# Six constant loads at the start of a fused attention layer: one semaphore shared in turn, or one semaphore each

## What was changed

Each of the six constant loads goes on a chain of its own (`w1`, `wg`, `w2`, `w3`, `lr`, `lx`, in this order). VectorE and TensorE wait for all six chains where they waited for one count. The six chains are later used by other loads, whose counts now begin one load higher; on chain `w1` they begin five loads lower.

```diff
-        for (nm, dst, src) in (("mk", mk_sb[:, :], mk_h[:, :]),
-                               ("id", id_sb[:, :], id_h[:, :]),
-                               ("bq", bq_sb[:, :], bq_h[:, :]),
-                               ("bv", bv_sb[:, :], bv_h[:, :]),
-                               ("bo", bo_sb[:, :], bo_h[:, :]),
-                               ("i4", ind4_sb[:, :], i4_h[:, :])):
-            dma("sync", "w1", (lambda d, s: (lambda e: e.dma_start(d, s)))(dst, src))
-        ld_const = cnt["w1"]
-
-        wait("vector", "w1", ld_const)
+        const_chains = ("w1", "wg", "w2", "w3", "lr", "lx")
+        ld_pairs = []
+        for ci, (nm, dst, src) in enumerate((("mk", mk_sb[:, :], mk_h[:, :]),
+                                             ("id", id_sb[:, :], id_h[:, :]),
+                                             ("bq", bq_sb[:, :], bq_h[:, :]),
+                                             ("bv", bv_sb[:, :], bv_h[:, :]),
+                                             ("bo", bo_sb[:, :], bo_h[:, :]),
+                                             ("i4", ind4_sb[:, :], i4_h[:, :]))):
+            ch = const_chains[ci]
+            dma("sync", ch, (lambda d, s: (lambda e: e.dma_start(d, s)))(dst, src))
+            ld_pairs.append((ch, cnt[ch]))
+
+        for (ch, v0) in ld_pairs:
+            wait("vector", ch, v0)
...
-        wait("vector", "w1", ld_const)
+        for (ch, v0) in ld_pairs:
+            wait("vector", ch, v0)
...
                         wait("tensor", "v", evt[("wtern", c)])
-                        wait("tensor", "w1", ld_const)
+                        for (ch0, v0) in ld_pairs:
+                            wait("tensor", ch0, v0)
```

## The computation

```python
xn  = layernorm(x)                         # x: (2, 16384, 1024)
q   = xn @ w_q + b_q ; k = xn @ w_k + b_k ; v = xn @ w_v + b_v
# 16 heads of 64; each token sees itself and 3 neighbours on either side
attn = softmax(q . k_window / 8)           # 7 scores, invalid neighbours at -inf
att  = (attn @ v_window) @ w_o + b_o
s    = max(mean(|w|), 1e-5)                # ternary feed-forward weight
ffn  = xn @ (clip(round(w / s), -1, 1) * s).T
out  = x + att + ffn
```

## Where the time went without the edit

| what | before |
|---|---|
| time, median of 2 runs | 929.14 us (928.58 to 929.7) |
| the profiled execution: its own time | 930.66 us |
| span of its slowest core, the one shown | 929.1 us |
| spans of the 8 cores | 920.5 to 929.1 us |
| TensorE (PE) busy | 752.6 us, 81% of the span |
| VectorE (DVE) / ScalarE (ACT) / GpSimd (POOL) busy | 331.0 / 363.8 / 98.8 us |
| chain that ended last | PE 76%, DMA 15%, DVE 3%, issue 3% |
| of it, loads of x / of all weight stages | 5% / 8% (3 + 2 + 1 + 1 + 1) |

### Its profile

The page is one execution under the profiler, slowest core; times in us unless marked ns, Lnnn a source line. Parts: engine busy times, 40 slices in busy tenths (PEclk is TensorE's granted clock), DMA queues, the critical chain, the costliest instruction groups (busy, mean ns, idle before and its releaser), DMA issues.

```text
span 929.1 us, 21037 instructions; the slowest of 8 cores (920.5 to 929.1 us)
## 1 busy us (share of the span) xinstructions
PE 752.6 (81%) x7842; PEld 541.8 (58%) x7842; DVE 331.0 (36%) x703; ACT 363.8 (39%) x537; POOL 98.8 (11%) x72
## 2 busy tenths in 40 slices
PE   0000016899999999999999999999999999999983
PEld 0000014677777777776777777777777777777641
DVE  3111375323334334333334333333443343333221
ACT  0323112534444444444444444444444444444420
POOL 0000000001111111111111111111111111111112
PEclk9999999989999999999999999999999999999997
DMA  0469752111212221121222222122121221111111
GB/s 28 110 201 300 270 201 83 53 42 40 69 69 71 68 69 69 69 70 69 74 80 69 70 69 70 68 69 70 68 69 70 69 70 69 62 48 51 60 54 34
DMA packets 20528, 77.01 MB, mean 83 GB/s; under 512 B 1855, under 2 KB 1991, under 8 KB 20430
## 3 DMA queue, kind: packets, MB, share of 16 engines
q1 hardware_dynamic: 15582, 58.89, 17.9%
q0 software_dynamic: 4848, 16.78, 6.2%
HBM read 58.89 MB, written 16.78 MB: 81 GB/s over the span
## 4 chain that ended last, share of the span: by engine, by line
PE 76%; DMA 15%; DVE 3%; issue 3%; ACT 2%; DVEq 0%; POOL 0%; SPq 0%; ACTq 0%; POOLq 0%
PE p_qk L477 24%; PE p_of L733 13%; PE p_qk L698 13%; PE p_qk L642 13%; DMA xl<-x 5%; PE p_sc L761 3%; DMA wstage<-wq 3%; PE p_sc L593 3%; PE p_of L727 2%; PE p_qk L490 2%; DMA wstage<-wf 2%; PE p_tx L429 1%; DMA wstage<-wk 1%; DMA wstage<-wv 1%; DMA wstage<-wo 1%
## 5 line engine op out<-in xcount | busy, mean ns | idle before, releaser
L823 POOL TENSOR_TENSOR osb<-osb,xr 122x1024 f32<-122x1024 f32 (+1 forms) x34 | 79.9, 2350 | 802.7 <-DVE osb L817 802.7
L477 PE MATMUL p_qk<-xnt,wq_b 128*128 128x122 bf16 (+1 forms) x2176 | 128.2, 217 | 4.6 <-DVE attok L803 1.8
L698 PE MATMUL p_qk<-wfT_b,xnt 128*122 128x512 bf16 (+1 forms) x544 | 123.6, 380 | 9.7 <-DVE xnt L443 4.7
L477 PEld LDWEIGHTS p_qk<-xnt,wq_b 128*128 128x128 bf16 x2176 | 119.4, 98 | 13.9 <-issue 13.9
L733 PE MATMUL p_of<-wo_b,atT 128*122 128x512 bf16 (+1 forms) x544 | 126.6, 386 | 0.0
L642 PE MATMUL p_qk<-wv_b,xnt 128*128 128x512 bf16 (+1 forms) x544 | 124.6, 383 | 0.1
L477 PE MATMUL p_qk<-xnt,wk_b 128*128 128x122 bf16 (+1 forms) x2176 | 121.2, 215 | 0.3 <-ACT qme L524 0.3
L617 DVE TENSOR_TENSOR au_buf<-e_buf,mk_sb 128x976 bf16<-128x976 bf16 (+1 forms) x68 | 46.9, 689 | 208.1 <-ACT e_buf L606 208.1
L477 PEld LDWEIGHTS p_qk<-xnt,wk_b 128*128 128x128 bf16 x2176 | 115.6, 97 | 7.6 <-issue 7.5
L524 ACT CAST qme<-p_qk 64x488 bf16<-64x488 f32 (+1 forms) x86 | 39.3, 478 | 192.7 <-PE p_qk L490 185.6
L733 PEld LDWEIGHTS p_of<-wo_b,atT 128*122 128x122 bf16 (+1 forms) x544 | 70.4, 134 | 54.2 <-issue 16.0
(11 more groups left out here) (82 smaller groups left out, 729.3 us busy)
## 6 DMA issues: line engine op xcount, KB each, us to landing
xl<-x SPq DMA_DIRECT2D x33, 488.0 KB
xr<-x SPq DMA_DIRECT2D x33, 488.0 KB
out<-osb POOLq DMA_DIRECT2D x33, 488.0 KB, 7.9
wstage<-wf SPq DMA_DIRECT2D x8, 1024.0 KB, 5.7
wstage<-wq SPq DMA_DIRECT2D x8, 512.0 KB, 12.1
wstage<-wk SPq DMA_DIRECT2D x8, 512.0 KB, 6.0
wstage<-wv SPq DMA_DIRECT2D x8, 512.0 KB, 6.0
wstage<-wo SPq DMA_DIRECT2D x8, 512.0 KB, 5.3
```

The lines of the kernel that those rows point to most:

```text
L477: f = (lambda pp, m2, k2, c2, r2, wb2, st2, sp2: (lambda e: e.matmul(p_qk[0:128, c2:c2 + psz_of(pp)], wb2[0:128, k2 * H + 128 * m2: k2 * H ...
L698: f = (lambda ii, k2, j2, q2: (lambda e: e.matmul(p_qk[0:tsz_of(ii), 512 * j2:512 * j2 + 512], xnt_ap()[:, k2, q2:q2 + tsz_of(ii)], wfT_b[ ...
L823: inc("gpsimd", "g", (lambda ii, s2, o2: (lambda e: e.tensor_add(osb[0:tsz_of(ii), o2 * H:(o2 + 1) * H], osb[0:tsz_of(ii), o2 * H:(o2 + 1) ...
```

## Timing with the edit

Run time went down by 0.57%.

With the change the kernel took 923.58 us (median of 9 runs, 922.15 to 925.53), beside 928.88 us for the kernel before (8 runs): a ratio of 0.9943 with a 95% interval of 0.9932 to 0.9955, or 5.3 us (4.2 to 6.3) less. Ratios and medians here leave out executions in which one die was disturbed, and each experiment is compared with runs of the kernel before that were made beside it.

What follows compares the result with a forecast made beforehand. The prediction took the start to be bound by SyncE's loads issued one after another with semaphore waits, and TensorE to hold the chain from about 171 us. 929.1 - 5.5 + 0.2 gave about 923.8 us, range 920.5 to 928.

Steps and rivals of the forecast that it cites:

- The main cause: At the start SyncE issues loads one after another; without five waits between constants, everything behind the first x load moves earlier.
- The size of the shift: First load of x, at the start: issued at 5 to 6 us instead of 10.95, a gain of 5 to 6 us.
- held until the sixth constant lands: First load of x shares the sixth constant's chain and waits for its landing, given 2 to 3 us.
- VectorE's set-up stays hidden: VectorE's set-up, ending at 21.26 us, moves forward as much as x and stays hidden behind the first load of x.
- The extra waits: Five more semaphore waits ahead of each of eight weight-transpose groups: a few tenths of a microsecond in all, mostly hidden.
- the sum: Whole kernel: 929.1 - 5.5 + 0.2, about 923.8 us, which is 0.6%.
- The way to the other side: Weight loads: cores line up differently, a 70 us phase runs a third slower, 24 us lost, 947 us; slower by over 2%: 0.01.

## Review

### Why the prediction was right

The forecast was 923.8 us, and 923.58 us was measured. The main cause is the one it gave: SyncE issues the loads of the start in order, and five constants that each waited for the one before to land pushed the first load of x back. With the change that load was issued at 5.23 us instead of 10.04 us (means of the eight cores), the first weight load 4.9 us earlier, TensorE's first projection 4.9 us earlier, and the kernel ended 5.3 us (4.2 to 6.3) earlier. With the constants made serial again and everything else of the change kept, the kernel took 1.0018 (1.0006 to 1.0031) of the time before: the gain is the overlap of the constants and nothing else of the change.

*A constant's turn costs its landing, and hardly its bytes.* Before, the five constants that were waited for took 1.35 to 2.03 us each on the first four cores, but for one of 2.51 us: the mask of 91.5 KB 1.95 to 2.03 us, a bias of 4 KB mostly 1.35 to 1.68 us; issued back to back the six cost SyncE 0.27 to 0.42 us each on the slowest core. "DMA: Bandwidth & Descriptors" of the Trainium skill, section "Anatomy of one DMA — SWDGE (gpsimd) path", gives about 2.0 us as the fixed cost of one load, mostly for the confirmation that the last byte has landed. The rows agree in size, though these loads are issued from SyncE and not on the path for which the page fits that number.

*The size of the shift.* The forecast of 5 to 6 us for the first load of x was slightly high. It was read from the slowest core alone, whose load of the bias `bv` took 2.51 us and which issued x at 10.95 us; the other seven stood at 9.64 to 10.12 us. The mean shift is 4.8 us. The load is held until the sixth constant lands, as forecast (2.00 us from issue). That this wait is a loss is not so: with a semaphore of its own for the sixth constant, x was issued 1.7 us earlier, but the first weight load followed only 0.4 us earlier, and the kernel took 0.9948 (0.9929 to 0.9967) of the time before.

*VectorE's set-up stays hidden.* This held. With its memsets started at 1 us and SyncE left alone the kernel took 0.9997 (0.9985 to 1.0009) of the time before. With x loaded ahead of overlapping constants the set-up even ended 1.9 us later than before (23.1 beside 21.3 us, each on its slowest core), and that kernel was 7.7 us faster.

*The extra waits.* The five more waits ahead of each group of weight transposes were put at 0.2 us in all, mostly hidden, and cost 0.70 us on the chain: the last group of transposes started 1.05 us after its weight was ready, and 0.35 us with one wait instead of six. This term was mis-sized by half a microsecond.

*Why the sum still met the time.* In the two profiled executions the mean span fell by 5.7 us: 4.9 up to the first weight load, 0.5 between there and the last weight load, minus 0.5 up to the first projection (the extra waits), and 0.8 in the tail behind it, where a short drop of TensorE's clock struck six of eight cores before and four after. The second and the fourth of these are differences between two executions and not shown to be the change's. The terms that are shown, 4.9 us less 0.7, make 4.2 us, the edge of the measured 4.2 to 6.3. So the mechanism and the size were right, but that the sum met the time to 0.2 us is luck.

*The way to the other side*, weight loads that run slower because the cores stand to each other differently, did not come: from the first to the last issue of a weight load 101.5 us passed before and 101.0 us after, in the mean of the cores.

### What to carry to other kernels

A start that one queue issues in order is a chain of landings: give independent loads a semaphore each. The gain is less than the sum of the landings that leave the chain. Here five turns took 8.66 us (mean of the eight cores); issuing the constants still took 2.11 us of that, and the first load of x, which now waits for the sixth constant, gave back 1.74 us. The 4.81 us left reached the weight loads, which the same queue issues, and the end in full as far as the intervals tell. Then ask which load the chain starts with. Here the large load of x ahead of the overlapping constants brought 7.7 us instead of 5.3 us, while ahead of constants that still waited for each other it brought only 2.8 us. Waits on many semaphores ahead of one instruction are not free (0.70 us for five on TensorE here), so wait for the one that is needed.

### What the runs showed of the hardware that was not expected

A small load behind a large one on the same queue can take as long as the large one: the mask, 91.5 KB, took 11.65 us behind a load of x and 1.95 us in front of it. A tile of x loads slowly on an otherwise idle core: 488 KB took 11.56 us. Busy time by stretch of the kernel after (us, busy time of each engine with its instructions, granted TensorE clock, share of the 16 DMA engines, GB/s), first with one load of x in flight, then with the weights':

```profile
5.00:16.00 11.00, 0.00 (x0) 0.00 (x0) 7.32 (x13) 0.00 (x0) 0.00 (x0) 1.00 0.12 45
...
60.00:100.00 40.00, 0.00 (x0) 0.00 (x0) 7.83 (x12) 11.48 (x11) 0.00 (x0) 1.00 0.86 276
```

With x alone the DMA engines are busy at a share of 0.12, which is what 2 of 16 would give, at 45 GB/s; the weights reach 0.86 and 276 GB/s. "DMA: Bandwidth & Descriptors" of the Trainium skill, section "Why a DMA increments its semaphore by 16 and not by 1", says that a load is spread over the largest number of engines, up to 16, that divides the slowest dimension of both its sides; 122 rows would get 2. The share agrees, and so does the late mask, if two of its parts stand behind x on those engines. The same trace has a residual load of x with another number of rows, the last one with 70 (280 KB), which by that rule gets 14. Stretches of the kernel after, its core 0, first with a residual load of 122 rows, issued at 872.41 us, and then with the one of 70 rows, issued at 889.65 us beside a store of 488 KB:

```profile
877.00:884.00 7.00, 6.91 (x43) 4.23 (x41) 0.64 (x1) 1.01 (x1) 0.00 (x0) 1.00 0.13 52
890.40:894.00 3.60, 2.81 (x25) 1.70 (x24) 0.00 (x0) 1.79 (x3) 0.28 (x1) 0.97 0.69 218
894.00:900.00 6.00, 6.00 (x28) 3.14 (x27) 0.45 (x1) 1.72 (x3) 0.00 (x0) 1.00 0.01 3
```

The load of 122 rows still moves at a share of 0.13 more than 11 us after its issue; the one of 70 rows, with 0.57 of the bytes, and the store beside it are through within 4.4 us. That agrees with the rule, too; no run changed the number of rows alone.

TensorE's granted clock fell for a short while on some cores and not on others of the same execution. Stretches of 10 us of the kernel after, its core 0 and then its core 4:

```profile
170.00:180.00 10.00, 8.03 (x50) 4.46 (x48) 3.20 (x8) 5.95 (x9) 0.00 (x0) 1.00 0.13 52
180.00:190.00 10.00, 8.65 (x96) 7.76 (x97) 3.56 (x9) 2.25 (x4) 0.00 (x0) 0.66 0.13 53
```

```profile
180.00:190.00 10.00, 9.36 (x156) 8.61 (x157) 3.29 (x9) 2.60 (x5) 0.00 (x0) 1.00 0.14 55
```

A mean of 0.66 is a stretch partly at the lower of the two levels, 1.2 GHz, the rest at 2.4 GHz; before it TensorE had been busy 8.03 of 10 us, in its first tiles. From the first projection to the end core 0 took 771.4 us and core 4 767.2 us, so the drop goes with some 4 us, nearly as much as the change gained. Cores with and without it occur in every kernel here, and what selects them was not tested.
